# The first step's key, query and value projections placed between the last eight tiles of the convolution

### What does this kernel compute?

```python
# x: (64, 32, 512); cond: (64, 128).  64 sequences of 32 tokens = 2048 tokens = 16 tiles of 128
h = conv1d(x, weight, 9 taps, pad 4, groups=4) + (cond @ c_weight.T)[:, :, None] + bias
q = (h @ ((qw_q - 8) * repeat(scales_q, 128, axis=0)))     # 32 heads of 128, hidden size 512
k = (h @ ((qw_k - 8) * repeat(scales_k, 128, axis=0)))     # 8 heads
v = (h @ ((qw_v - 8) * repeat(scales_v, 128, axis=0)))     # 8 heads
q, k = rope(q), rope(k)
p = softmax(causal(q @ k.T / sqrt(128)))                   # within each sequence of 32
x = x + (p @ v) @ ((qw_o - 8) * repeat(scales_o, 128, axis=0))
y = (mix(cond)[:, k] * weight[k]) @ x + bias               # per-sequence mixed 1x1 convolution
x = x + (y @ kernel + bias + low-rank terms of 8 groups)
```

### Which lines change?

- TensorE makes keys, queries and values of step 0 (which read the tokens of tiles 0 to 3 only) in the last eight tiles, t = 8 to 15: slice kt of step 0 is spread over tiles 8+2kt and 9+2kt, three projections behind each tile's convolution matmuls and ahead of its transposes. Those eight tiles use one PSUM bank for the convolution (`s_bank`) and one for the transposes (`v_bank`), since the four query banks, the key bank and `t_bank` hold the projections; the first eight tiles alternate between pairs of banks as before.
- ScalarE has the rescales of step 0 between the bias and the rounding of each tile.
- The weights of the first group are loaded singly between tiles 4 to 8 of x, not all behind tile 7. The fourth landing buffer of x moves from `work` to the (larger) `wo_land`, so the first output weights are loaded once the convolution is done.
- Keys of step 1 are interleaved with the queries of step 1. In step 0, GpSimd makes one head of step 1's queries ahead of the softmax's last multiplication, one weight conversion moves from ahead of it to behind the queries; VectorE makes its head of cosines earlier in step 0, and the clears of `acc` follow the cosines of step 0; ScalarE's exponential of step 0 stands behind three of the copies of step 1's queries.
- All later steps keep their order of work.

The diff, cut to its core:

```diff
-        wo_land = sb("wo_land", [P, REP * HID])
+        wo_land = sb("wo_land", [P, BPT * XW])[:, :]
+        convw = sb("convw", [P, FOLDS * 32])[:, :]
...
-        h_tile = [work[:, 512 * s:512 * s + 512] for s in range(2)]
+        h_tile = [work[:, 6656 + 512 * s:7168 + 512 * s] for s in range(2)]
...
-            def load_tiles(i):
-                for r in range(RAW):
-                    sp.wait_ge(conv_done, RAW * i + r - RAW + 1)
-                    load_tile(RAW * i + r, r)
-
-            load_tiles(1)
-            for c in range(CHUNKS):
-                load(0, c)
-            with sp.Fori(2, TILES // RAW) as i:
-                load_tiles(i)
-            load_wo(0)
+            for t in range(RAW, TILES):
+                sp.wait_ge(conv_done, t - RAW + 1)
+                load_tile(t, t % RAW)
+                if t == RAW:
+                    load(0, C_K)
+                if t < RAW + REP:
+                    load(0, C_Q + t - RAW)
+                if t == RAW + REP:
+                    load(0, C_V)
...
+            sp.wait_ge(conv_done, TILES)
+            load_wo(0)
...
-            for n in range(STEPS - 1):
+            cosine_k(1)
+            turn_k(1)
+            take_qk(1, C_K)
+            softmax_less_max(0)
+            add_k(1)
+            cosine_q(1, 0)
+            sine_q(1, 0)
+            softmax_norm(0)
+            for h in range(1, REP):
+                if h != DVE_HEAD:
+                    cosine_q(1, h)
+                sine_q(1, h)
+            take_qk(1, C_Q)
+            for n in range(1, STEPS - 1):
...
-                nc.scalar.activation(h_tile[s], q_bank[s][:, :], ACT.Identity,
+                nc.scalar.activation(h_tile[s], (q_bank[s] if t < 2 * RAW else s_bank)[:, :], ACT.Identity,
...
-                    ktn(q_bank[2 + s][:, :]), ACT.Identity).then_inc(hT_hi_ok, 1)
+                    ktn((q_bank[2 + s] if t < 2 * RAW else v_bank)[:, :]), ACT.Identity).then_inc(hT_hi_ok, 1)
...
-            four_tiles(2)
-            four_tiles(3)
-            hT_high(TILES - 1, 1)
...
+                act.wait_ge(mix_ok, 2 * MIX - 1)
...
-                rescale_q(n + 1, 0)
-                rescale_q(n + 1, 1)
-                if n == 0:
+                if n:
+                    rescale_q(n + 1, 0)
+                    rescale_q(n + 1, 1)
...
+                else:
+                    rescale_k(1, 0)
+                    rescale_q(1, 0, (0, 1))
+                    rescale_k(1, 1)
+                    rescale_q(1, 0, (2, 3))
+                    rescale_k(1, 2)
+                    rescale_q(1, 1, (0, 1))
+                    take_k(1)
+                    rescale_q(1, 1, (2, 3))
                     rescale_q(1, 2)
-                exps(n)
-                if new_wo:
-                    take_wo(n, 0)
-                if n:
-                    rescale_q(n + 1, 2)
-                else:
                     copy_v(0)
...
+                    for h in range(REP - 1):
+                        take_q(1, h)
+                    exps(0)
+                    take_q(1, REP - 1)
...
             act.wait_ge(ratio_step, 4)
-            for kt in range(KT - 1):
-                rescale_k(0, kt)
-                rescale_v(0, kt)
-                rescale_q(0, kt)
-            take_k(0)
-            take_v(0)
-            for h in range(REP):
-                take_q(0, h)
-            for kt in range(KT - 1):
-                rescale_k(1, kt)
-            take_k(1)
+            for t in range(2 * RAW, TILES):
+                kt = (t - 2 * RAW) // 2
+                bias_h(t, t % 2)
+                if t == 2 * RAW:
+                    hT_high(t - 1, 1)
+                if kt < KT - 1:
+                    if t % 2 == 0:
+                        rescale_k(0, kt)
+                        rescale_q(0, kt, (0, 1))
+                    else:
+                        rescale_q(0, kt, (2, 3))
+                        rescale_v(0, kt)
+                elif t % 2 == 0:
+                    take_k(0)
+                    take_q(0, 0)
+                    take_q(0, 1)
+                else:
+                    take_q(0, 2)
+                    take_q(0, 3)
+                    take_v(0)
+                hT_high(t, t % 2)
...
-            four_tiles(2, (lambda: mix_weights(4, 5), lambda: mix_weights(6, 7)))
-            four_tiles(3)
-            hT_low(TILES - 1, 1)
-
+            for t in range(2 * RAW - 1, TILES):
+                hT_low(t, t % 2)
+                if t == 2 * RAW - 1:
+                    mix_weights(4, 5)
+                if t == 2 * RAW:
+                    mix_weights(6, 7)
...
                 softmax_max(n)
+                if n == 0:
+                    cosine_q(1, DVE_HEAD)
...
-                if n + 1 < STEPS:
+                if 0 < n < STEPS - 1:
                     cosine_q(n + 1, DVE_HEAD)
...
+            for h in range(REP):
+                cosine_q(0, h)
             dve.wait_ge(conv_done, TILES)
             for b in range(BLOCKS):
                 clear(b)
-            for h in range(REP):
-                cosine_q(0, h)
...
             def convolve(i, r):
                 pe.wait_ge(x_in[r], 16 * (i + 1))
+                dst = q_bank[r % 2] if i < 2 else s_bank
                 for k in range(FOLDS):
                     for b in range(BPT):
                         first = b * XW + k * FOLD
-                        last = nc.tensor.matmul(q_bank[r % 2][b * SEQ:(b + 1) * SEQ, :], convw[:, k * 32:(k + 1) * 32],
+                        last = nc.tensor.matmul(dst[b * SEQ:(b + 1) * SEQ, :], convw[:, k * 32:(k + 1) * 32],
                                                 raw[r][:, first:first + HID], start=k == 0, stop=k == FOLDS - 1)
                 last.then_inc(conv_done, 1)
 
             def turn_h(t, s):
                 pe.wait_ge(h_ok, t + 1)
-                used(pe, hT_ok, t - 1)
-                turn(q_bank[2 + s], h_tile[s]).then_inc(ht_done, 1)
+                if t < 2 * RAW:
+                    used(pe, hT_ok, t - 1)
+                    turn(q_bank[2 + s], h_tile[s]).then_inc(ht_done, 1)
+                else:
+                    pe.wait_ge(hT_ok, t)
+                    turn(v_bank, h_tile[s]).then_inc(ht_done, 1)
...
-            with pe.Fori(2, TILES // RAW) as i:
-                four_tiles(i)
...
+            def first_queries():
+
+                for kt in range(KT):
+                    keys(1, kt)
+                    for h in (2 * (kt % 2), 2 * (kt % 2) + 1):
+                        if kt < 2:
+                            pe.wait_ge(q_out, h + 1)
+                        query(1, h, kt // 2)
+                for h in range(REP):
+                    query(1, h, 2)
+                scores(0)
+                turn_values(0)
+                for h in range(REP):
+                    query(1, h, 3)
+                pe.wait_ge(hT_ok, TILES)
+
...
             def body(n):
 
-                for h in range(REP):
-                    if n:
...
-                            scores(0)
-                        turn_values(n)
+                    queries_and_output(n)
+                else:
+                    first_queries()
...
-            pe.wait_ge(su_dve, 7 + 2 * BPT)
-            for kt in range(KT):
-                keys(0, kt)
-                values(0, kt)
-                for h in range(REP):
-                    query(0, h, kt)
-            for kt in range(KT):
-                keys(1, kt)
+            for t in range(2 * RAW, TILES):
+                kt = (t - 2 * RAW) // 2
+                if t == 2 * RAW:
+                    pe.wait_ge(su_dve, 7 + 2 * BPT)
+                else:
+                    pe.wait_ge(h_ok, t)
+                convolve(t // RAW, t % RAW)
+                if t == 2 * RAW:
+                    turn_h(t - 1, 1)
+                if t % 2 == 0:
+                    keys(0, kt)
+                    query(0, 0, kt)
+                    query(0, 1, kt)
+                else:
+                    pe.wait_ge(hT_ok, 2 * RAW)
+                    query(0, 2, kt)
+                    query(0, 3, kt)
+                    values(0, kt)
+                turn_h(t, t % 2)
             for n in range(STEPS - 1):
                 body(n)
 
```

More of the change, by code:

```diff
@@ L76, in build @@
         scale = sb("scale", [P, KV_HEADS * CHUNKS, KT])
-        scale_inv = sb("scale_inv", [P, KV_HEADS * CHUNKS, KT])
         gsel = sb("gsel", [P, 1024])[:, :]
-        wo_land = sb("wo_land", [P, REP * HID])
+        wo_land = sb("wo_land", [P, BPT * XW])[:, :]
+        convw = sb("convw", [P, FOLDS * 32])[:, :]
         wo = sb("wo", [P, REP * HID], F32R)
@@ L99, in build @@
         probT = work[:, 7680:8192]
+        scale_inv = work[:, 7680:7680 + KV_HEADS * CHUNKS * KT].rearrange("p (c k) -> p c k", k=KT)
         cosT, sinT, limit = con[:, COS:COS + 32], con[:, SIN:SIN + 32], con[:, LIM:LIM + 32]
@@ L112, in build @@
                               ("mixk", P, MIX * 32), ("h1", P, BATCH), ("h2", P, BATCH), ("att", BATCH, MIX),
```

(111 more changed lines are left out.)

### What did one profiled run look like?

One profiled execution on the slowest core, in us unless ns is written; L12 is line 12 of the kernel. 1 busy time (PEld: TensorE's weight loads), 2 busy tenths in 40 slices (PEclk: granted clock), 3 DMA queues, 4 the chain that ended last, 5 costly groups with the idle time before them and its releaser, 6 DMA issues.

```text
span 936.9 us, 18237 instructions
## 1 busy us (share of the span) xinstructions
PE 894.2 (95%) x6779; PEld 681.5 (73%) x6779; DVE 656.7 (70%) x988; ACT 668.3 (71%) x1116; POOL 583.8 (62%) x476
## 2 busy tenths in 40 slices
PE   6998799999999999999999999999999998889997
PEld 2335478878887888788778878887888785557775
DVE  1644287888888888888878878788888888553332
ACT  2337768888888888888888888888888885344431
POOL 0303777788678878777887788777867676412221
PEclk9998999999999999999999999999999999999999
DMA  8871111212121213112121212121211105003222
GB/s 318 338 284 25 32 58 32 83 34 69 24 79 35 69 27 90 40 61 73 42 68 24 80 35 68 29 86 35 69 23 24 24 23 175 1 23 88 78 81 68
DMA packets 34116, 68.29 MB, mean 73 GB/s; under 512 B 4930, under 2 KB 14154, under 8 KB 30579
## 3 DMA queue, kind: packets, MB, share of 16 engines
q1 hardware_dynamic: 34034, 67.22, 23.5%
HBM read 46.23 MB, written 4.19 MB: 54 GB/s over the span
## 4 chain that ended last, share of the span: by engine, by line
PE 63%; POOL 22%; ACT 6%; issue 6%; DVE 2%; DMA 1%; SPq 0%; POOLq 0%; ACTq 0%; DVEq 0%
PE bank L1071 12%; POOL work L374 11%; PE bank L1072 11%; POOL work L364 9%; PE bank L1114 7%; PE bank L1115 7%; PE bank L1000 6%; PE bank L1044 5%; PE bank L1006 4%; PE bank L1138 4%; PE bank L1140 3%; ACT work L551 2%; PE bank L1251 1%; PE bank L1125 1%; PE bank L1215 1%
## 5 line engine op out<-in xcount | busy, mean ns | idle before, releaser
L899 DVE SCALAR_TENSOR_TENSOR acc<-bank,wo_scale,acc 128x512 f32<-128x512 f32 x512 | 370.0, 740 | 70.7 <-PE bank L1115 68.4
L1071 PE MATMUL bank<-hT_hi,w 128*128 128x512 f32 x640 | 262.5, 410 | 10.5 <-ACT bank L558 9.1
L543 ACT ACTIVATE bank<-bank,scale 128x512 f32<-128x512 f32 x384 | 237.1, 661 | 44.8 <-PE bank L1072 36.8
L1072 PE MATMUL bank<-hT_lo,w 128*128 128x512 f32 x640 | 253.1, 395 | 0.0
L1114 PE MATMUL bank<-ctx_hi,wo 128*128 128x512 f32 x512 | 205.3, 401 | 7.0 <-DVE ctx_lo L889 3.7
L1115 PE MATMUL bank<-ctx_lo,wo 128*128 128x512 f32 x512 | 200.8, 392 | 0.0
L374 POOL TENSOR_TENSOR work<-work,con 128x512 f32<-128x512 f32 x128 | 173.2, 1365 | 7.3
L1071 PEld LDWEIGHTS bank<-hT_hi,w 128*128 128x128 f32 x640 | 122.0, 191 | 53.3 <-ACT bank L558 20.2
L364 POOL TENSOR_TENSOR work<-work,con 128x512 f32<-128x512 f32 x93 | 120.2, 1292 | 51.6 <-ACT work L551 51.6
L1072 PEld LDWEIGHTS bank<-hT_lo,w 128*128 128x128 f32 x640 | 122.3, 191 | 21.8
L1114 PEld LDWEIGHTS bank<-ctx_hi,wo 128*128 128x128 f32 x512 | 96.4, 188 | 40.1 <-DVE acc L899 15.8
(11 more groups left out here) (115 smaller groups left out, 1253.4 us busy)
## 6 DMA issues: line engine op xcount, KB each, us to landing
acc<-in_x_taps SPq DMA_DIRECT2D x12, 1040.0 KB, 7.3
w<-in_qw SPq DMA_DIRECT2D x48, 256.0 KB, 4.3
wo_land<-in_wo SPq DMA_DIRECT2D x8, 1024.0 KB, 5.2
work<-plain_k SPq DMA_DIRECT2D x64, 128.0 KB, 2.3
work<-work SPq DMA_DIRECT2D x64, 128.0 KB, 2.3
work<-in_x_taps SPq DMA_DIRECT2D x4, 1040.0 KB, 5.6
work<-in_x SPq DMA_DIRECT2D x8, 512.0 KB, 3.6
out_x<-acc SPq DMA_DIRECT2D x16, 256.0 KB, 2.7
```

Source lines behind the costliest of these rows:

```text
L543: nc.scalar.activation(q_bank[h][:, :], q_bank[h][:, :], ACT.Copy, scale=scale_of(n // BLOCKS, C_Q + h, kt)).then_inc(q_scaled, 1)
L899: nc.vector.scalar_tensor_tensor(out=at, in0=(s_bank, v_bank)[k % 2][:, :], scalar=wo_scale[:, bass.ds(g * PARTS + KT * h + k, 1)], in1=at ...
L1071: nc.tensor.matmul(dst[:, :], at, hi, start=kt == 0, stop=False, skip_group_check=kt > 0)
L1072: return nc.tensor.matmul(dst[:, :], at, lo, start=False, stop=True, skip_group_check=kt > 0)
```

### How long did it take before?

| | before |
|---|---|
| median of 3 runs | 939.16 us (937.74 to 940.21) |
| the profiled execution | 938.76 us, span 936.9 us |
| mean granted TensorE clock | 0.986 of full speed |
| busy, PE / ACT / DVE / POOL | 95% / 71% / 70% / 62% |
| chain that ended last, by engine | PE 63%, POOL 22%, ACT 6%, issue 6%, DVE 2% |
| 60 to 70 us: PE busy, granted clock | 8.88 us, 1.00 |
| 70 to 80 us | 9.48 us, 0.83 |
| 80 to 90 us | 6.21 us, 0.90 |
| 90 to 100 us | 9.57 us, 0.76 |
| 100 to 110 us | 6.20 us, 0.92 |
| 110 to 120 us | 7.13 us, 0.84 |
| 120 to 130 us | 10.00 us, 0.89 |
| 160 to 180 us | 19.92 us, 1.00 |

### Faster or slower?

Faster: a run takes 0.81% less time than it did.

| | before | after |
|---|---|---|
| median of 7 runs | 937.79 us (936.52 to 940.21) | 930.57 us (928.81 to 932.96) |
| ratio of the two, 95% interval | | 0.9919 (0.9902 to 0.9937) |
| the profiled execution | 938.76 us, span 936.9 us | 928.81 us, span 927.0 us |
| mean granted TensorE clock | 0.986 | 0.992 |
| chain that ended last | PE 63%, POOL 22% | PE 78%, POOL 10% |

The change saves 7.2 us by the medians, 0.8%. The two profiled executions differ by 9.9 us: the one after happens to be the fastest of its seven, and the one before lies 1 us above its median.

A forecast was written before the change was run, and what follows sets the result against it. Steady attention was taken as bound by TensorE, its start by a chain of latencies after the sixteenth tile. Sum: 939.2 - 7.9 (earlier second scores) + 0.3 (clock or waits) = 931.6 us, between 927.5 and 936.5 us.

The forecast's parts named there:

- Only the start of the steady part can move: Attention's steady part is bound by TensorE, so only its start moves; the second scores start 7.9 us earlier.
- A tile grows from 3.31 to 4.8 us: Last eight convolution tiles: six more matmuls make each 4.8 us, so they run from 41.8 to about 80.2 us.
- ScalarE's twelve rescales and copies set the first scores, near 90 us: Step 1's rescales and copies, 0.6 us each, about 81.6 to 89 us; first scores near 90 instead of 98.5 us.
- The product that closes the first softmax near 101.5 us: Softmax's normalising product comes at about 101.5 instead of 107.06 us, one addition and one head's two products now ahead.
- Five products instead of seven behind it, last sine near 109.5 us: GpSimd behind the normalising product: five products of 1.25 us instead of seven; last sine ends near 109.5, not 117.4 us.
- A small loss in the clock: After the second scores, a little is lost in the clock or in waits for next keys and values: 0.3 us.
- The way to the other side: Last eight tiles take about 6.1 us each, stretch ends 10 us later, time about 942 us; chance of slower 0.05.

### Why was the prediction right, and which steps were off?

The forecast was 931.6 us, and the kernel took 930.57. The main cause of the gain of 7.2 us is that the chain of latencies of the first attention step (projection slices with their rescales, rotary products, first softmax) now starts while the convolution still runs, and not behind its sixteenth tile. With the overlap and the old order of the softmax work the kernel took 933.2 us (0.9957 of before); with the new order alone it took 938.0 us (1.0003); with both 930.6 (0.9919). So the order gains 2.6 us behind the overlap and nothing without it, though in the profiles it shortens the way from the first to the second scores by about as much in both, 1.6 and 1.5 us; why is open. The other cause that was tried, TensorE's clock, is a part of the gain: with TensorE's idle time between 69 and 118 us filled by matmuls whose results nobody reads, the kernel before ran at the full clock from 70 to 120 us and took 935.1 us (0.9965), a third of the gain by the medians and over two fifths by the ratios. How much of the overlap's own gain comes through the clock was not separated.

Point by point:

- **Only the start of the steady part can move.** Right. From the third group of scores on, every kernel went by the same 22.1 us a step (22.65 each fourth), and the third group starts 10.5 us earlier in the profile after than in the one before. The second group starts 9.0 us earlier where 7.9 were forecast; without 1.7 us of chance in the convolution, told of in the next point, it is 7.3.
- **A tile grows from 3.31 to 4.8 us.** Right: the starts lie 4.72 to 4.76 us apart. One bank each for convolution and transposes did no harm, but for the first of the eight tiles, 5.9 us long: it holds the transposes of the tile before it too, and its own waited 0.6 us for VectorE, which still made weights for the last stage. The stretch began at 39.6 us and not 41.8: in the profile before TensorE ran tile 7 at the 1.2 GHz level for 4.5 us, after in 2.8; since kernels with the same program up to there fell on both sides, that is chance. It was 1.7 us of luck in this profile.
- **ScalarE's twelve rescales and copies set the first scores, near 90 us.** Right: ScalarE did them without a pause from 79.6 us on and the scores started at 87.46. That the stretch began 2.2 us earlier than summed explains most of the difference.
- **The product that closes the first softmax near 101.5 us.** Right in number (100.94), but by luck: two errors cancel, the early start of the stretch and a longer way. The forecast gave 11.5 us from the start of the first scores to this product; it took 13.5, and 10.6 in the kernel with the clears spread over VectorE's idle time. The clears of the accumulator, four of 1.76 us, had been behind the last convolution on VectorE, under work that took long; with the projections moved ahead they stand between the products of step 0 and the first scores, and these are read 4.0 us after they are done. The clears themselves started late: of VectorE's four rotary products ahead of them two took 1.77 us each beside products of GpSimd, where all four took 0.68 to 0.72 in the kernel before. The prediction did not look at what else is in VectorE's queue.
- **Five products instead of seven behind it, last sine near 109.5 us.** Right: it ended at 108.38, 7.4 us behind the start of the product that closes the softmax, where it was 10.3 before. Putting the order back made the distance between the first and second scores 1.6 us longer.
- **A small loss in the clock.** The size was missed, and partly the sign. Idle time and low clock moved together: behind 4.7 us of idle time, ahead of the transposes of the values, TensorE's granted clock was 0.51 from 94 to 100 us. ScalarE waited there for single projections, 0.26 us at most, but the chain that ended last ran over GpSimd. TensorE was at full clock for the second scores and the step behind them; before, that step took 1.6 us longer. With the 9.0 us up to the second scores, and less 0.9 us for a longer tail, this makes all but 0.2 of the 9.9 us between the profiled pair. The runs may vary with the same thing: the two fastest after took 927.0 and 927.6 us (span) at a mean clock of 0.992, the two slowest 930.9 and 931.2 at 0.989 and 0.990; but one of 929.1 us had 0.992 as well.
- **The way to the other side** was a stretch of tiles at 6.1 us under a low clock. It didn't come: the granted clock was 1.00 from 40 to 90 us, and TensorE's longest wait from 38 us to the end of the first scores was 0.6 us.

Two matmuls of 512 columns start 0.43 us apart at the low level in these traces and 0.23 at the full one. The Trainium skill, "TensorE: Matmul & The Clock Gate", section "Wait — 56ns, not 53.3ns?", has 426.7 and 215.7 ns for the same thing; the first agrees, the second is measured a little higher here, with a weight load for each matmul. The same page says under "What's actually happening" that "the default state is throttled, and activity releases the throttle"; by that rule matmuls of no use should do as well as work, and the trace of the run with filled idle time agrees with it (granted clock 1.00 in each stretch from 70 to 120 us, 0.85 in the mean before).

What would an earlier reading of the scores have been worth? Spreading the clears won 2.8 us up to the second scores, a GpSimd addition of 2.72 us instead of 1.27 already paid for, and left the time at 930.1 us. In its profile 2.2 us were given back between the second and the third scores. The second scores ran at the 1.2 GHz level behind 4.1 us of idle time (3.7 us instead of 2.0), and two clears now stood ahead of the context on VectorE, which read the second scores 4.8 instead of 3.4 us behind their start. With filler matmuls besides, the kernel took 928.05 us. That is the time which was expected, but the gain over the spread clears alone is not clear of noise, and only 0.9 us of it shows where the filler is.

The place of the weight loads is worth nothing that can be measured: with the six loads together behind tile 7 of x the kernel took 929.8 us. The keys of step 1 interleaved with its queries, and the larger landing buffer with its later load of output weights, were not tried by themselves.

### What carries over to other kernels?

Where a dense stage is followed by a chain of short dependent steps on several engines, start the chain inside the stage if its first inputs are there early: all but the first of the eight tiles here grew by little more than the matmuls put into them (1.4 us), and the second scores came 9.0 us earlier, 1.7 of it chance. List then, engine by engine, what stands in each queue between the moved work and its reader: work that was free under the old wait, like the clears here, can become the new wait. And look at the clock when a wait is removed: idle time on TensorE can move to another place, as it did ahead of the second scores with the clears spread, and what runs behind it there may be on the path.

### What did the runs show of the hardware?

- The length of a single wait doesn't tell whether TensorE's granted clock falls to its 1.2 GHz level. With the clears spread, waits of 0.86, 1.31 and 0.17 us between 91 and 98.3 us were followed by matmuls 0.43 us apart from 98.77. In the changed kernel a single wait of 2.67 us ahead of the second scores was followed by no fall; in the kernel before one of 2.78 us at the same place was, a little over 1 us into the scores. The clock was also low in tile 7 of the convolution in six of eight profiles and not in two, so that one profile of a kernel is uncertain by 1.7 us from this alone.
- GpSimd's products took 1.3 us, and 1.73 where VectorE multiplied two operands in SBUF at the same time (97.90 us after). The Trainium skill, "SBUF — State Buffer", section "Who interferes with whom", says that a VectorE instruction with two SBUF inputs contends with a GpSimd instruction that reads SBUF, and that one with at most one SBUF input, outside the perf modes that use two ports, does not. The trace agrees on both. VectorE's cosine products (L884), which have two inputs in SBUF, took 0.68 us each at 80.3 us, ahead of GpSimd's, and 1.77 beside them. Under the clears, from 85.4 to 93.5 us after, the products took 1.28 and 1.29 us. The addition of 2.72 us lay beside a clear, a product and a reduction; one product would account for about 0.5 us of the 1.45 extra, and the rest stays unexplained.
